# Where the rows of a mixture of experts are put in token order: by scatters in the routed steps, or by gathers in the last stage

**Profile.** How to read it: one execution, slowest core, us unless ns; L and a number is a source line. 1 busy time by engine, 2 the same in 40 slices (tenths; PEclk the granted TensorE clock), 3 DMA queues, 4 the chain that set the end, 5 groups by cost and what they waited for, 6 DMA issues and landing times.

```text
span 859.5 us, 20915 instructions
## 1 busy us (share of the span) xinstructions
PE 785.8 (91%) x7222; PEld 661.5 (77%) x7222; DVE 490.7 (57%) x1144; ACT 441.0 (51%) x845; POOL 257.3 (30%) x318
## 2 busy tenths in 40 slices
PE   4888899699969899999999999999999999977893
PEld 3777776476647677999999989999999998865772
DVE  6888868888898776444434453333333333353464
ACT  6665466365636544565465555555555555524350
POOL 5666756557655730000000000000000000263655
PEclk9999999899979999999999999999999999996997
DMA  9464341647464535344322554454545452142334
GB/s 307 157 221 135 137 168 54 233 154 233 142 221 153 197 118 185 124 165 153 123 68 97 158 183 161 158 160 146 172 135 175 128 186 86 45 125 74 119 119 134
DMA packets 70379, 129.11 MB, mean 150 GB/s; under 512 B 12248, under 2 KB 56480, under 8 KB 63920
## 3 DMA queue, kind: packets, MB, share of 16 engines
q1 hardware_dynamic: 64176, 111.57, 39.3%
q0 software_dynamic: 6144, 16.79, 6.1%
HBM read 88.29 MB, written 40.04 MB: 149 GB/s over the span
## 4 chain that ended last, share of the span: by engine, by line
PE 69%; DVE 15%; issue 6%; POOL 4%; ACT 2%; DMA 2%; another core or an unknown queue 2%; DVEq 0%; SPq 0%; POOLq 0%; ACTq 0%
PE ps_h L1266 28%; PE ps_v L1286 27%; PE ps_v L1406 6%; PE ps_h L1338 4%; DVE xn L844 3%; PE ps_t L1202 2%; DVE prob L968 2%; POOL w_split L609 2%; PE ps_t L1352 1%; DVE p_t L982 1%; POOL y_rows L666 1%; DVE acc L1171 1%; DVE h_split L893 1%; ACT h L693 1%
## 5 line engine op out<-in xcount | busy, mean ns | idle before, releaser
L893 DVE TENSOR_TENSOR h_split<-h,h_split 128x512 f16<-128x512 f32 (+1 forms) x224 | 144.8, 655 | 164.0 <-ACT h_split L699 160.9
L693 ACT ACTIVATE h<-ps_h,b_fc 128x256 f32<-128x256 f32 (+1 forms) x320 | 125.9, 444 | 170.9 <-PE ps_h L1266 170.9
L666 POOL DMA_INDIRECT y_rows<-slots_y,y_row_all x64 | 64.4, 1007 | 480.9 <-DMA slots_y<-prob 437.8
L1266 PE MATMUL ps_h<-x_t,w_split 128*128 128x256 f16 (+1 forms) x1920 | 193.3, 261 | 0.0
L1286 PE MATMUL ps_v<-w_stage,h_split 128*128 128x256 f16 x1704 | 192.6, 273 | 0.0
L1266 PEld LDWEIGHTS ps_h<-x_t,w_split 128*128 128x128 f16 x1920 | 170.5, 98 | 17.0
L1286 PEld LDWEIGHTS ps_v<-w_stage,h_split 128*128 128x128 f16 x1704 | 165.1, 98 | 18.4
L699 ACT CAST h_split<-h 128x512 f16<-128x512 f32 (+1 forms) x224 | 131.1, 585 | 10.4 <-ACT h L693 0.4
L1266 PE MATMUL ps_h<-x_t,w_shared 128*128 128x256 f16 x768 | 94.0, 278 | 13.4 <-issue 13.0
L693 ACT ACTIVATE h<-ps_h,b_t 128x256 f32<-128x256 f32 x128 | 53.5, 468 | 99.6 <-PE ps_h L1266 58.1
L1266 PEld LDWEIGHTS ps_h<-x_t,w_shared 128*128 128x128 f16 x768 | 75.0, 99 | 29.4 <-issue 19.8
(11 more groups left out here) (153 smaller groups left out, 624.4 us busy)
## 6 DMA issues: line engine op xcount, KB each, us to landing
w_split<-wpack SPq DMA_DIRECT2D x17, 1024.0 KB, 5.1
w_stage<-wpack SPq DMA_DIRECT2D x17, 1024.0 KB, 5.0
wpack<-w_split SPq DMA_DIRECT2D x16, 1024.0 KB, 5.1
w_stage<-in_L_ffn_Wfc_dram SPq DMA_DIRECT2D x8, 1024.0 KB
w_stage<-in_L_ffn_Wproj_dram SPq DMA_DIRECT2D x8, 1024.0 KB
x_split<-slots_x SPq DMA_DIRECT2D x31, 256.0 KB, 3.5
slots_y<-prob SPq DMA_DIRECT2D x31, 256.0 KB, 3.2
b_pj<-in_L_ffn_bproj_dram SPq DMA_DIRECT2D x40, 128.0 KB, 3.1
```

The costliest lines, as they stand in the source:

```text
L666: g.indirect_dma_start(y_rows[:, n, kk, :], None, slots_y, bass.IndirectOffsetOnAxis(ap=y_row_all[:, c:c + 1], axis=0)).then_inc(s_gat[n], 16)
L693: ins = nc.scalar.activation(h32[:, hc, 0:n], ps_h[:, hc * TILE:hc * TILE + n], ACT.Gelu_apprx_tanh, bias=bias[:, hc:hc + 1], scale=1.0 / WS)
L893: ve.tensor_tensor(h_split[par][:, 1, 2 * b:2 * b + 2, 0:n], h32[:, 2 * b:2 * b + 2, 0:n], h_split[par][:, 0, 2 * b:2 * b + 2, 0:n], ALU.s ...
L1266: ins = mm(ps_h[:, hc * TILE:hc * TILE + cols], wv[:, wl, c, hc * P:(hc + 1) * P], x[:, xl * DC + c, 0:cols], start=n == 0, stop=n == 3 * ...
```

**Old kernel.**

| what | us |
|---|---|
| median of 3 runs | 867.32 (866.02 to 872.22) |
| the profiled execution | 861.36, of which the span is 859.5 |
| TensorE busy, 400 to 740 us (routed steps) | 340.00 of 340 |
| VectorE busy, 400 to 600 us | 84.7 of 200 |
| whole span: TensorE, VectorE, ScalarE, GpSimd busy | 785.8, 490.7, 441.0, 257.3 |
| store of a full tile to `slots_y`, issue to landing | 3.2 |

**Task.**

```python
xn = _layernorm(x)
# attention, one batch of 512 queries and 1024 keys at a time
qk = jnp.einsum('bsd,btd->bst', xn, k)
softmax_qk = jax.nn.softmax(qk * scale[:, None, :], axis=-1)
attn = jnp.einsum('bst,btv->bsv', softmax_qk, v)
# experts
shared = new_gelu(xf @ Wfc_s + bfc_s) @ Wproj_s + bproj_s
topk_p, topk_i = jax.lax.top_k(jax.nn.softmax(xf @ Wr), 2)
topk_p = topk_p / jnp.sum(topk_p, axis=-1, keepdims=True)
for e in range(8):
    h = new_gelu(xf @ Wfc[e] + bfc[e]) @ Wproj[e] + bproj[e]
    routed = routed + h * gate[:, e:e + 1]
out = x + attn + shared + routed
```

**Change tried.** Each row in `slots_x` gets two more float32 numbers (the token's first expert, and twice its number), so that it is 1,032 bytes long. In a routed step VectorE keeps them, and makes of them and the step's expert the row of `tokens_y` in which each result belongs: twice the token, plus 1 if the expert isn't its first. GpSimd scatters the results there, each scatter waiting for the one before. Padding rows go to two spare rows. The projection bias is read from a copy in DRAM with the expert's number behind it. The index work of VectorE after the mixed steps is gone. In the last stage the sync engine loads the two rows of 128 tokens with one plain load of 256 KB, once all scatters have landed, and VectorE adds them in another order: tokens of tiles 8 to 15 first, with `acc` evicted before.

```diff
+ROWX = ROW + 4
...
-    slots_y = dram("slots_y", (BLOCKS * P, D), f32)
+    slots_x = dram("slots_x", (SPARE + TILE, ROWX), f16)
+    tokens_y = dram("tokens_y", (TOP * TOKENS + TOP, D), f32)
+    bias_e = dram("bias_e", (EXPERTS, D + 1), f32)
...
+        LATE = list(range(NA * SUB, QT)) + list(range(NA * SUB))
+        PER = QT // (SHARED - NA)
+
+        def scattered(j, par, mixed):
+
+            if mixed:
+                return j * 24 + par * 8
+            return j * 32 - 16 * HALVES
...
+            sp.dma_start(bias_e[:, 0:D], bproj).then_inc(s_bias_e, 16)
+            sp.dma_start(bias_e[:, D:D + 1].rearrange("e o -> o e"), iota_e[0:1, :], allow_slow_non_contiguous=True
+                         ).then_inc(s_bias_e, 16)
...
-            def store_slots(j, par, half, mixed):
-                wait_ge(sp, s_ev, 2 * (R0 + j) + 2)
-                if half:
-                    dst, src = rows(slots_y, (j - 1) * (P // 2) + FULLS * TILE, P), y_sb[par][:, 0:1, :]
-                elif mixed:
-                    dst, src = rows(slots_y, j * (TILE // 2), TILE), y_sb[par][:, :, :]
-                else:
-                    dst, src = rows(slots_y, (j - HALVES) * TILE, TILE), y_sb[par][:, :, :]
-                sp.dma_start(dst, src).then_inc(s_y_out[par], 16)
...
+            def load_y(p):
+
+                u, n = LATE[p], p % GATHERS
+                if p >= GATHERS:
+                    wait_ge(sp, s_gated, 2 * (p - GATHERS) + 2)
+                sp.dma_start(y_rows[:, n, :, :],
+                             tokens_y[u * P * TOP:(u + 1) * P * TOP, :].rearrange("(p k) d -> p k d", k=TOP)
+                             ).then_inc(s_gat[n], 16)
+
+            def store_out(u):
                 sp.dma_start(out_rows[u * P:(u + 1) * P, :], acc[:, u, :]).then_inc(s_out, 16)
+
+            wait_ge(sp, s_y_out, scattered(ROUTED, 0, False))
+            for p in range(GATHERS):
+                load_y(p)
+            for g in range(SHARED - NA):
+                for p in range(g * PER, (g + 1) * PER):
+                    if p + GATHERS < QT:
+                        load_y(p + GATHERS)
+                    if LATE[p] < NA * SUB:
+                        wait_ge(sp, s_gated, 2 * p + 2)
+                        store_out(LATE[p])
+                for a in range(SUB):
+                    u = (NA + g) * SUB + a
+                    wait_ge(sp, s_gated, 2 * LATE.index(u) + 2)
+                    wait_ge(sp, s_ev, 2 * (S3 + g) + a + 1)
+                    store_out(u)
             wait_ge(sp, s_out, 16 * QT)
...
+                    end = x_split[i % 3][:, a, ROW:].bitcast(f32)
+                    g.tensor_copy(end[:, 0:1], exp_all[:, (i * SUB + a) * TOP:(i * SUB + a) * TOP + 1]).then_inc(s_row_tail, 1)
+                    g.tensor_copy(end[:, 1:2], token_2[:, i * SUB + a:i * SUB + a + 1]).then_inc(s_row_tail, 1)
+                wait_ge(pool, s_row_tail, 2 * SUB * (i + 1))
...
-            wait_ge(pool, s_y_rows, Y_ROWS)
-            for par in range(2):
-                wait_ge(pool, s_y_out[par], 16 * (ROUTED // 2))
-            for u in range(QT):
-                n = u % GATHERS
-                if u >= GATHERS:
-                    wait_ge(pool, s_gated, 2 * (u - GATHERS) + 2)
-                for kk in range(TOP):
-                    c = u * TOP + kk
-                    g.indirect_dma_start(y_rows[:, n, kk, :], None, slots_y,
-                                         bass.IndirectOffsetOnAxis(ap=y_row_all[:, c:c + 1], axis=0)
-                                         ).then_inc(s_gat[n], 16)
+            def scatter_y(j, par, mixed=False, first=False):
+
+                wait_ge(pool, s_to, j + 1)
+                wait_ge(pool, s_ev, 2 * (R0 + j) + 2)
+                for a in range(1 if mixed and par else SUB):
+                    if not first or a:
+                        wait_ge(pool, s_y_out, scattered(j, par, mixed) + 16 * a)
+                    g.indirect_dma_start(tokens_y, bass.IndirectOffsetOnAxis(ap=to_i[par][:, a:a + 1], axis=0),
+                                         y_sb[par][:, a, :], None).then_inc(s_y_out, 16)
+
+            scatter_y(0, 0, True, first=True)
+            scatter_y(1, 1, True)
+            with pairs(pool, 2, MIXED) as j:
+                scatter_y(j, 0, True)
+                scatter_y(j + 1, 1, True)
+            with pairs(pool, MIXED, ROUTED) as j:
+                scatter_y(j, 0)
...
+            def keep_tail(par, subs=SUB):
+
+                ve.tensor_copy(tail[par][:, 0:subs, :], x_split[par][:, 0:subs, ROW:].bitcast(f32)).then_inc(s_tail, 1)
...
             def copy_slots(j, par, n=TILE):
                 dve.wait_ge(s_tr2, j + 1)
+                if not (isinstance(j, int) and j < 2):
+                    dve.wait_ge(s_to, j - 1)
+                keep_tail(par, n // P)
...
+            def rows_of(j, par, half=False, mixed=False):
+
+                subs = 1 if half else SUB
+                dve.wait_ge(s_bpjx_in[par], nth(j, par))
+                dve.wait_ge(s_tail, j + 1)
+                if not (isinstance(j, int) and j < 2):
+                    dve.wait_ge(s_y_out, scattered(j - 1, 1 - par, mixed))
+                ve.scalar_tensor_tensor(out=to_i[par][:, 0:subs], in0=tail[par][:, 0:subs, 0], scalar=b_pj[par][:, D:D + 1],
+                                        in1=tail[par][:, 0:subs, 1], op0=ALU.not_equal, op1=ALU.add).then_inc(s_to, 1)
...
+            def body2(j, par, prev=False, this=False, following=False, mixed=True):
 
                 n = P if this else TILE
                 split_h(R0 + j, par, n, banks=(0, 1, 2))
+                rows_of(j - 1, 1 - par, prev, mixed)
                 copy_slots(j + 1, 1 - par, n=P if following else TILE)
                 split_h(R0 + j, par, n, banks=(3,))
                 evict2(j - 1, 1 - par, prev)
...
-            def add_routed(u):
-
-                n = u % GATHERS
-                dve.wait_ge(s_gat[n], 32 * (u // GATHERS + 1))
-                if u == 0:
+            def add_routed(p):
+
+                u, n = LATE[p], p % GATHERS
+                dve.wait_ge(s_gat[n], 16 * (p // GATHERS + 1))
+                if p == 0:
                     dve.wait_ge(s_gate, 3)
                 for kk in range(TOP):
                     if kk:
-                        dve.wait_ge(s_gated, 2 * u + 1)
+                        dve.wait_ge(s_gated, 2 * p + 1)
                     ve.scalar_tensor_tensor(out=acc[:, u, :], in0=y_rows[:, n, kk, :], scalar=gates[:, u, kk:kk + 1],
                                             in1=acc[:, u, :], op0=ALU.mult, op1=ALU.add).then_inc(s_gated, 1)
 
-            per = QT // (SHARED - NA)
             for i in range(NA, SHARED):
                 t = S3 + i - NA
                 split_h(t, i % 2)
                 if i == NA:
                     evict2(ROUTED - 1, 1)
                 else:
+                    if i > NA + 1:
+                        dve.wait_ge(s_gated, TOP * PER * (i - NA - 1))
                     evict_shared(i - 1, t - 1)
-                    for u in range((i - NA - 1) * per, (i - NA) * per):
-                        add_routed(u)
-            for u in range(QT - per, QT):
-                add_routed(u)
+                    dve.wait_ge(s_ev, 2 * t)
+                    for p in range((i - NA - 1) * PER, (i - NA) * PER):
+                        add_routed(p)
+            for p in range(QT - PER, QT):
+                add_routed(p)
...
```

More of the change, by code:

```diff
@@ L79, in dram @@
         return nc.dram_tensor(name, shape, dt, kind="Internal").ap()
-    slots_x = dram("slots_x", (SPARE + TILE, ROW), f16)
-    slots_y = dram("slots_y", (BLOCKS * P, D), f32)
+    slots_x = dram("slots_x", (SPARE + TILE, ROWX), f16)
+    tokens_y = dram("tokens_y", (TOP * TOKENS + TOP, D), f32)
+    bias_e = dram("bias_e", (EXPERTS, D + 1), f32)
     key_scale = dram("key_scale", (SHARED, SUB * D), f32)
@@ L111, in moe_attention_block @@
         neg_half = sb("neg_half", [P, SUB], f32)
-        zeros = sb("zeros", [P, 1, ROW], f16)
+        zeros = sb("zeros", [P, 1, ROWX], f16)
+        token_2 = sb("token_2", [P, QT], f32)
         one_row = sb("one_row", [P, EXPERTS], f32)
@@ L123, in moe_attention_block @@
         xn = sb2("xn", [P, SUB, D], f32)
-        x_split = [sb(f"x_split{n}", [P, SUB, ROW], f16) for n in range(3)]
+        x_split = [sb(f"x_split{n}", [P, SUB, ROWX], f16) for n in range(3)]
         wr32 = sb("wr32", [P, DC, EXPERTS], f32)
@@ L138, in moe_attention_block @@
         half_from = sb("half_from", [P, EXPERTS], f32)
-        half_shift = sb("half_shift", [P, EXPERTS], f32)
-        shift_t = sb("shift_t", [P, QT * TOP], f32)
-        y_row_all = sb("y_row_all", [P, QT * TOP], i32)
         gap_all = sb("gap_all", [P, QT], f32)
@@ L149, in moe_attention_block @@
         b_fc = sb2("b_fc", [P, HC], f32)
-        b_pj = sb2("b_pj", [P, D], f32)
+        b_pj = sb2("b_pj", [P, D + 1], f32)
+        tail = sb2("tail", [P, SUB, 2], f32)
+        to_i = sb2("to_i", [P, SUB], i32)
```

(92 more changed lines are left out.)

**Predicted.** TensorE was taken as busy throughout the routed steps; unhindered, its last stage would end the kernel at about 829 against a span of 859.5. Terms -30 + 5 + 3 = -22 us gave 845 us, range 836 to 858 in 8 of 10.

**Outcome.** Run time went down by 3.4%.

The kernel takes 837.27 us (median of 4 runs, 832.8 to 843.4) where the kernel before takes 866.67 us: the ratio is 0.9661 with a 95% interval of 0.9576 to 0.9746, so 29 us less. The time before is the median of four runs now, 862.8 to 872.2. The profiled execution of the kernel after took 832.8 us, its span is 831.0. Medians are over all runs of a kernel, and the ratios with their intervals over its fast runs, those within 1.5% of its fastest.

A forecast was written before the change was run, and what follows sets the result against it.

The forecast's parts named there:

- the stage that gains: Last stage: TensorE busy 87.95 of 118 us; unhindered the kernel would end at about 829 against a span of 859.5.
- the cause of its holes: Last stage: TensorE's idle holes begin some 10 us after the gathers, so most were taken as the gathers' doing.
- the gain from holes: Last stage: holes where TensorE waits only for its own issue, some 16 us, all but 5 us to go.
- the tail of gathers: End of the last stage: back-to-back GpSimd gathers, some 14 us, taken away by plain loads one group of adds ahead.
- the caution that 5 us of holes would remain: Last stage: of some 16 us of holes, 5 us were let remain, entering the sum as +5.
- The scatters in the routed steps are free: Routed steps: chained scatters need 7 to 8 us per full step of 10.5 us, so they fit.
- the strongest way to the other side: 22 full routed steps: scatters landing in over 5 us open issue holes, 1.5 us a step, 878 us; slower: chance 0.06.
- The stages ahead: Setup and first stage: four small copies before each of 16 groups of scatters, 3 us given back.

**Why the prediction was right, and where its steps missed.**

The forecast was 845 us in a range of 836 to 858, faster; measured are 837.27 us. The direction, the stage that gains and the cause of its holes were right. Two terms of the sum were not, and that their errors partly cancelled is luck: the gain from holes was put 14.6 us too low, that from the tail of gathers 9.3 too high.

**The main cause.** Before, the 64 indirect gathers that GpSimd issued in the last stage opened holes in TensorE's work, idle times in which the trace shows no wait but issue. The stage's 818 matmuls took 114.80 us, and take 89.24 after, 25.6 of the 28.5 us by which the profiled spans differ: 16.9 of idle time, and 8.7 by which the matmuls themselves took longer. Part of the 8.7 is the granted clock, which had a mean of 0.57 for 13.7 us, after the holes had begun. Over that stretch and the 4.5 us behind it 63 matmuls took 11.84 busy us, where at the pace of after they take 6.87, so by this estimate the lower clock costs 5.0 us at most. Shown two ways: the kernel before with those gathers replaced by plain loads of the same bytes by the sync engine, and nothing else changed, took 832.53 us, its 818 matmuls 89.24; and the kernel after with 40 gathers whose data nobody reads, all of them over before TensorE's last matmul, took 859.44 us, its matmuls 106.55. The holes come from indirect transfers that GpSimd issues one behind another, not from the order of the adds, nor from the bytes (whether plain transfers issued by GpSimd would open them as well, no run tells): rows of 256 bytes in place of 1 KB left the matmuls at 105.37 us where 64 spare gathers of 1 KB had made them 104.54.

**The price of the holes, the first step that missed.** It was said that 30 us could be had, 16 in holes of which 11 would be won, and 14 in the tail of gathers. The traces say 25.6 in holes, all of it won, and 4.7 in the tail. Three things made the term for the holes too small. The first is a miscount of the blocks of 48 matmuls, which take 5.24 us each: the up block at 742.64 us, from which the sum counted sixteen, is that of the stage's second tile. One up block, and the down block of the last routed step, lay before it, and from it on there are fifteen. Unhindered TensorE would have been done at 742.64 + 15 x 5.24 = 821.2, where it was done at 846.8. The second is the caution that 5 us of holes would remain: after, TensorE is busy for 89.24 of 89.24 us. The third, 4.3 us, was booked as tail: from TensorE's last matmul to the end it was 12.7 us, and with the 3 for the last eviction and store taken off 9.7, not 14.

**The tail, the second.** It was to go altogether, as the loads would be one group of adds ahead. The four buffers hold only one group, and so the last four loads, 4.68 us on the chain of waits, and their adds still stand behind TensorE's last matmuls: 8.0 us from the last matmul to the end, where 3 were reckoned.

**The scatters in the routed steps are free, as foretold.** The routed stage takes 391.48 us with 71 scatters and took 391.49 without. The argument was that two scatters in a chain need 7 to 8 us (1 of GpSimd and 2.5 to land for each) and so fit into a step of 10.5. Measured are steps of 10.9 us and scatters that take 2.4 to 6.5 us from issue to landing, 3.6 in the median: the longest is over the 5 us that the strongest way to the other side named, and the steps kept their length. The 64 scatters of the setup leave TensorE little to wait for either: 0.2 us of issue before and 0.6 after in the first 340 us. The danger named there, that they might open holes there as well at 1.5 us a step, was a real one, though landing times alone don't bring it about: with five spare gathers more in each full step, seven indirect transfers in all, the kernel took 883.67 us, 1.75 us more for each full step. Two a step cost nothing and seven cost that; where the price begins between them wasn't tried.

**The stages ahead cost 1.8 us in the profiled execution,** where 3 us were allowed for. This term can't be judged by one trace, as this part varies by more: with the same code there up to one added constant, the first routed matmul came at 345.5 to 353.0 us in the kernels with spare gathers, and at 342.3 after. The largest piece is one collision of VectorE with GpSimd. Timeline, first of the kernel after, then of the one with 64 spare gathers, at the same point of the work:

```profile
198.60 5.22 POOL L639 TENSOR_TENSOR w_split<-w_stage,w_split 128x256 f16<-128x256 f32 x8
...
200.78 1.25 DVE L885 TENSOR_SCALAR xn<-acc,mean_var,rstd 128x256 f32<-128x256 f32 x2
```

```profile
198.64 5.07 POOL L642 TENSOR_TENSOR w_split<-w_stage,w_split 128x256 f16<-128x256 f32 x8
...
200.72 9.70 DVE L899 TENSOR_SCALAR xn<-acc,mean_var,rstd 128x256 f32<-128x256 f32 x2
...
203.67 1.26 POOL L633 TENSOR_TENSOR acc<-acc,b_pj_s 128x512 f32<-128x512 f32 x1
...
204.90 5.05 POOL L642 TENSOR_TENSOR w_split<-w_stage,w_split 128x256 f16<-128x256 f32 x8
```

Two normalizations that take 1.25 us take 9.70, until GpSimd's subtractions of weights are over, and TensorE waits. The same pair of normalizations took 1.25 us in the kernel after beside the same subtractions, so being there together isn't enough, and what decides isn't known. The traces of before and after hold two such collisions each, those with the first routed matmul at 349 us or later three. A third collision so goes with a late start of the routed stage, but isn't all of it: two kernels with spare gathers and two collisions had their first routed matmul at 345.5 and 346.8 us. That they make the spread of the runs after, 832.8 to 843.4 us, is likely but not shown, as only one of those runs has a trace.

The Trainium skill, "SBUF — State Buffer", section "SBUF: two separate sides", says that GpSimd and a VectorE operation in a two-port mode share a pair of ports, which whoever starts first holds for its whole instruction while the other is blocked. The 9.70 us for two operations of 1.25 agree in kind only. The wait goes on over more than one instruction of GpSimd, whose subtractions take 0.63 us each, and the 1.25 us beside such subtractions shows that they don't always block; in which mode the normalization ran, no row shows.

**What to carry to other kernels.**

An engine that is idle and off the path can still slow the one that sets the time: look at the main engine's "issue" time in the stretch where GpSimd issues indirect transfers in a row, and price it by timing the kernel with plain loads of the same bytes in place of the indirect ones, though its results are then wrong. If rows must be put in another order, spread the indirect transfers over steps in which there are few of them, and read them back with plain loads. When a sum starts at a block of the chain, check by the tile names or the count of blocks which block it is: one block here is 5.24 us.

**What the runs showed of the hardware that was not expected.**

- Indirect transfers issued by GpSimd in bursts of eight open holes in TensorE's work with nothing awaited. They made the same 818 matmuls longer by 25.6 us in the kernel before (59 gathers among them, 0.43 us each), by 17.3 beside 40 spare gathers (0.43 each) and by 15.3 beside 52 (0.29 each). Bytes don't matter: 256 or 1,024 per row, 105.37 and 104.54 us for the same matmuls.
- Fewer rows are worse, not better: 40 gathers of 16 rows cost 37.2 us, of 128 rows 17.3 us. Of that 20.1 and 10.6 us are idle time of TensorE, and the rest are longer matmuls, at mean granted clocks of 0.84 and 0.97. This was seen in one form of gather alone, and has no explanation here. Nor do the traces show by which way a gather reaches TensorE's issue.
- It happens in a loop as in straight code: 38.5 us over 22 steps with seven indirect transfers each, where two in each step cost nothing (391.48 against 391.49 us).
- VectorE's normalization of two rows of 256 numbers for each partition can take 9.70 us in place of 1.25 when it falls among GpSimd's subtractions, and can also take 1.25 beside them.
